# Row attention kernel: a rebuilt prologue and two moved GpSimd steps

## The chip, the cores and the metric

The kernel runs on one core of one Trainium2 chip. The metric is the device time of one execution in microseconds (us), from the median of several runs. The core has five instruction streams that run side by side and meet through semaphores: TensorE (PE: matrix products; PEld is its weight load), VectorE (DVE), ScalarE (ACT), GpSimd (POOL) and SyncE (SP, which here only issues DMAs; ACT issues a few as well). SPq and ACTq in the rows are DMA-issuing instructions of those two.

## The reference, cut to what matters

The input x has 256 x 256 positions of 256 channels. It is normalised over groups of 8 channels (32 groups, moments over all positions), then over the channels of each position with a weight and a bias; from that come q, k, v and a gate, 8 heads of 32. Each of the 256 columns i is one attention over its 256 rows. The result, gated and projected, is added to x.

```python
m = _gn(x)                                   # 32 groups, moments over the whole image
mu, var = mean(m, -1), mean(square(m - mu), -1)
m_norm = (m - mu) * rsqrt(var + EPS) * ln_w + ln_b
q, k, v = heads(m_norm @ wq.T), heads(m_norm @ wk.T), heads(m_norm @ wv.T)
gate = sigmoid(heads(m_norm @ wg.T + bg))
logits = einsum('bihqd,bihkd->bihqk', q, k) / sqrt(d)     # masked
o = einsum('bihqk,bihkd->bihqd', softmax(logits), v) * gate
out = x + transpose(o @ wo.T + bo)
```

## The kernel before, in words

**Prologue.** SP loads the five weights, small constants and the mask, and then x in 16 tiles of 4 MB (128 partitions x 8192 floats) into two buffers `xs`, each reload waiting until DVE has used the buffer (`s_stat_used`). DVE waits for all weights and constants, folds the layer norm's weight and bias into the weights, has PE transpose them, splits each into a rounded part `w_hi` and a rest `w_lo`, and only then runs `bn_stats` over the x tiles (L586; 32 groups a tile). After tile 16 it merges the statistics (`bn_aggr`, L594), PE averages over partitions in two steps, POOL makes the reciprocal root (L341, L342), DVE spreads scale and shift into rows. After that pair 0 and then pair 1 are prepared.

**A pair** is two columns i. Its chain: POOL scales and shifts x (`scale_x` L351, `shift_x` L357), DVE takes row statistics (L617, L624), POOL makes `row_rstd` (L365 adds eps, L367 takes the power) and normalises four blocks (`make_z`, L373), PE transposes (`zt`, L796), ACT and DVE split into `zt_hi`, `zt_lo`, PE computes q, k, v, g jobs (L804, L815) in two PSUM banks, ACT and DVE drain them into `stage_q`, `stage_k`; SP restacks q and k by 12 DMAs each (`stack_q` L245, `stack_k` L253), with a mask row (L258).

**A column c** of a pair (even: c = 2 pair, odd: c = 2 pair + 1): PE scores for the maxima (`run_sm` L853, four units), DVE maxima (L631), PE transposes them, a shift row goes by DMA into `qs` (`send_shift`, L477 on ACT); PE transposed scores (`run_st` L866, four units), ACT exponentials `exps` (L469, unit by unit), POOL `add_keys` (L404, twice a column), PE weighted sums and sums (L881, L896), DVE reciprocal, whose result goes out and comes back by DMA (`rsum_all`), DVE `gate` (L680), POOL `normalise` (L392, writes `og`), ACT `og_hi` (L485), POOL `og_lo` (L396), PE `out` job (L825), DVE drain into `xb`, which POOL has filled with x + bo (`add_bo`, L384), store.

**Order in the loop.** The order on every engine is written out by hand; `over_pairs` calls `body` for 128 pairs, two to a loop turn. Each body works on both columns of its pair and prepares pair + 1 and pair + 2. POOL's body is: `normalise` of the even column of the pair before, `make_rstd`, `og_lo` of that column, `make_z`, `add_keys` twice (even column), `normalise` and `og_lo` (odd column of the pair before), `scale_x`, `shift_x`, `add_keys` twice (odd column), `add_bo`. ACT ends its body with `og_hi` of the even column and the second k drain, and begins the next with `exps(c, 0)`. PE runs the second out job between unit 0 and unit 1 of the odd column's scores:

```python
run_st(c, 1, par, 0)
run_sm(c + 1, 0, next_half, 1 - par, 0)
run_job("out", 1, pair, -1, par)      # waits for og_lo of the odd column
run_st(c, 1, par, 1)
```

Ahead of the loop, PE runs all ten jobs of pair 0, the four units of column 0's maxima, the shift, and then the six zt, q and k jobs of pair 1, in this order; ACT and DVE drain in the same order.

## Time and profile before

| | |
|---|---|
| median of 3 runs | 4173.23 us (4171.88 to 4173.26) |
| profiled execution, its own time | 4171.68 us |
| its span, first to last instruction | 4169.9 us |
| busy, share of the span | PE 91%, weight load 77%, DVE 76%, ACT 44%, POOL 85% |
| granted TensorE clock, mean | 0.965 of full speed |
| chain that ended last, by engine | POOL 52%, issue 33%, then SP's queue and DMA with 4% each |

The rows of the timelines give start and duration in us, engine and line, output and input tile with their shapes, the number of instructions merged, and in brackets how long the engine sat idle before and who ended that. A busy share over the whole span mixes the prologue (the first tenth) with the loop.

### The profile page before, as it was taken

Reading aid. Unit: us, or ns where it says so; the run is one execution under the profiler, and the core shown is the slowest. Engines: PE = TensorE matmul, PEld = TensorE weight load, DVE = VectorE, ACT = ScalarE, POOL = GpSimd, SP = SyncE. Lnnn points to the kernel's source line nnn. Section 1 sums busy time; section 2 is a strip of 40 time slices with the busy share of each in tenths; the row PEclk is TensorE's granted clock in tenths of the full one; section 3 lists DMA queues with packets and bytes.
Section 4 is the critical chain, followed back from the end, with each engine's and each line's share of the span. In section 5 each row is a group of like instructions: output and inputs, shape, how many; then the busy total and the mean of one; then the engine's idle time right before and its main releaser. Section 6 shows DMA issues by size and latency. Waiting matters only on the chain.

```text
span 4169.9 us, 106026 instructions
## 1 busy us (share of the span) xinstructions
PE 3789.4 (91%) x36896; PEld 3219.0 (77%) x36896; DVE 3178.8 (76%) x6351; ACT 1838.9 (44%) x2305; POOL 3543.8 (85%) x2196
## 2 busy tenths in 40 slices
PE   0039999999999999999999999999999999999998
PEld 0027888888888888888888888888888888888886
DVE  7947777777777777777777777777777777777775
ACT  0004444444444444444444444444444444444443
POOL 0038999999999999999999999999999999999995
PEclk6559999999999999999999999999999999999998
DMA  7926666676767676767676766667676767676764
GB/s 301 365 49 176 180 180 184 177 187 172 187 175 187 173 189 173 188 173 188 173 187 177 185 180 179 185 175 189 171 186 175 189 172 188 174 188 174 188 170 124
DMA packets 439286, 764.39 MB, mean 183 GB/s; under 512 B 69452, under 2 KB 108492, under 8 KB 437196
## 3 DMA queue, kind: packets, MB, share of 16 engines
q1 hardware_dynamic: 394200, 742.98, 65.9%
q10 hardware_dynamic: 45056, 21.00, 1.9%
q8 instruction: 19, 0.31, 0.0%
q14 instruction: 11, 0.09, 0.0%
HBM read 272.70 MB, written 84.16 MB: 86 GB/s over the span
## 4 chain that ended last, share of the span: by engine, by line
POOL 52%; issue 33%; SPq 4%; DMA 4%; PE 3%; DVE 3%; POOLq 1%; DVEq 0%; ACT 0%; ACTq 0%
POOL key_sums L404 18%; POOL xn L373 11%; POOL og L392 7%; POOL xn L351 7%; POOL xb L384 6%; SPq L245 2%; DMA xs<-in_x_dram 2%; PE psum L804 2%; DVE gn_stats L586 1%; POOL row_rstd L367 1%; SPq L253 1%; DMA rsum_all<-rsum_rows 1%; POOL og_lo L396 1%; PE psum L853 1%; PE psum L866 0%
## 5 line engine op out<-in xcount | busy, mean ns | idle before, releaser
L631 DVE TENSOR_REDUCE neg_max<-psum 128x2 f32<-128x512 f32 x2048 | 1315.9, 685 | 223.3 <-PE psum L853 223.1
L404 POOL TENSOR_TENSOR key_sums<-probs 128x1024 f32<-128x1024 f32 x512 | 1220.6, 2396 | 202.6 <-ACT probs L469 202.6
L469 ACT ACTIVATE probs<-psum 128x1024 f32<-128x1024 f32 x1024 | 1049.0, 1024 | 558.0 <-PE psum L866 557.9
L866 PE MATMUL psum<-qs,ks 99*128 99x256 f32 x4096 | 680.8, 288 | 69.7 <-ACT probs L469 69.3
L853 PE MATMUL psum<-ks,qs 97*128 97x256 f32 x4096 | 658.7, 283 | 16.3 <-DMA ks<-stage_k 12.7
L485 ACT ACTIVATE og_hi<-og 128x512 fp32r<-128x512 f32 x256 | 161.7, 632 | 1111.8 <-POOL og L392 1111.8
L853 PEld LDWEIGHTS psum<-ks,qs 97*128 97x128 f32 x4096 | 597.6, 190 | 68.4 <-issue 8.3
L866 PEld LDWEIGHTS psum<-qs,ks 99*128 99x128 f32 x4096 | 560.1, 191 | 97.4 <-ACT probs L469 96.3
L373 POOL TENSOR_SCALAR xn<-xn,row_mv,row_rstd 128x256 f32<-128x256 f32 x512 | 619.7, 1226 | 0.0
L881 PE MATMUL psum<-probs,v 128*32 128x256 f32 x8192 | 499.1, 384 | 1.6 <-issue 1.2
L673 DVE RECIPROCAL rsum<-psum 128x128 f32<-128x128 f32 x256 | 243.6, 952 | 250.1 <-PE psum L896 250.1
L396 POOL TENSOR_TENSOR og_lo<-og,og_hi 128x512 fp32r<-128x512 f32 x256 | 329.4, 1287 | 107.0 <-ACT og_hi L485 97.2
L881 PEld LDWEIGHTS psum<-probs,v 128*32 128x32 f32 x8192 | 240.2, 110 | 182.2 <-issue 33.0
L351 POOL TENSOR_TENSOR xn<-xt,gn_scale_row 128x1024 f32<-128x1024 f32 x128 | 306.5, 2395 | 34.7 <-PE psum L796 33.4
L825 PE MATMUL psum<-w_hi_o,og_hi 128*128 128x256 f32 x1024 | 310.8, 303 | 25.9 <-POOL og_lo L396 16.6
L392 POOL TENSOR_TENSOR og<-og_raw,rsum_all 128x512 f32<-128x512 f32 x256 | 329.2, 1286 | 5.6 <-DMA rsum_all<-rsum_rows 4.8
L357 POOL TENSOR_TENSOR xn<-xn,gn_shift_row 128x1024 f32<-128x1024 f32 x128 | 307.3, 2401 | 10.0
L384 POOL TENSOR_TENSOR xb<-xb,bo_row 128x1024 f32<-128x1024 f32 x128 | 305.2, 2384 | 0.0
L815 PE MATMUL psum<-w_hi_v,zt_lo 128*128 128x256 f32 x1024 | 289.0, 282 | 0.0
L815 PE MATMUL psum<-w_lo_v,zt_hi 128*128 128x256 f32 x1024 | 288.9, 282 | 0.0
L815 PE MATMUL psum<-w_hi_v,zt_hi 128*128 128x256 f32 x1024 | 288.1, 281 | 0.1
L825 PE MATMUL psum<-w_lo_o,og_hi 128*128 128x256 f32 x1024 | 287.6, 281 | 0.0
(127 smaller groups left out, 7694.0 us busy)
## 6 DMA issues: line engine op xcount, KB each, us to landing
qs<-stage_q SPq DMA_DIRECT2D x1536, 128.0 KB, 2.4
ks<-stage_k SPq DMA_DIRECT2D x1536, 128.0 KB, 3.0
xs<-in_x_dram SPq DMA_DIRECT2D x16, 4096.0 KB, 12.2
xt<-in_x_dram SPq DMA_DIRECT2D x128, 512.0 KB, 4.1
xb<-in_x_dram SPq DMA_DIRECT2D x128, 512.0 KB, 3.7
rsum_all<-rsum_rows SPq DMA_DIRECT2D x256, 256.0 KB, 3.1
out_dram<-xb SPq DMA_DIRECT2D x128, 512.0 KB, 3.5
rsum_rows<-rsum ACTq DMA_DIRECT2D x256, 64.0 KB, 2.8
```

Of the source, the lines that this page charges most:

```text
L351: nc.gpsimd.tensor_tensor(xn[:, :, :], xt[:, :, :, :].rearrange("p q i c -> p (q i) c"), rows, ALU.mult)\
L373: last = nc.gpsimd.tensor_scalar(xn[:, r, :], xn[:, r, :], row_mv[:, r, 0:1], row_rstd[:, r:r + 1], ALU.subtract, ALU.mult)
L384: nc.gpsimd.tensor_tensor(rows, rows, bo_row[:, :].unsqueeze(1).to_broadcast([P, NQ * 2, C]), ALU.add)\
L392: nc.gpsimd.tensor_tensor(og[:, :, :], og_raw[:, :, :], rsum_all[:, b], ALU.mult).then_inc(s_og, 1)
L404: nc.gpsimd.tensor_tensor(key_sums[:, m, :, :], probs[:, m, 0, :, :], probs[:, m, 1, :, :], ALU.add)\
L469: nc.scalar.activation(probs[:, unit // 2, unit % 2, :, :].rearrange("p g q -> p (g q)"), st_psum.rearrange("p b n -> p (b n)"), ACT.Exp). ...
L631: nc.vector.tensor_reduce(neg_max[:, :, unit + 4 * h], sm_psum[:, h, :].rearrange("p (q k) -> p q k", q=NQ), X, ALU.max, negate=True).then ...
L815: last = nc.tensor.matmul(ps[:, q * HD:(q + 1) * HD], lhs, w[:, c, :], start=(n == 0), stop=(n == 5))
L825: last = nc.tensor.matmul(ps[:, q * C:(q + 1) * C], ogt[number][a][:, m, q * P:(q + 1) * P], w[:, m, :], start=(n == 0), stop=(n == 5))
L853: last = nc.tensor.matmul(sm_psum[:, h, q * S:(q + 1) * S], qs[par][0:ROWS_MAX, head, col * S + q * P:col * S + (q + 1) * P], ks[par][0:RO ...
L866: last = nc.tensor.matmul(st_psum[:, g // 2, (g % 2) * S:(g % 2 + 1) * S], ks[par][0:ROWS_ALL, 4 * m + g, col * S + k * P:col * S + (k + 1 ...
L881: last = nc.tensor.matmul(o_psum[32 * g:32 * g + 32, m * S:(m + 1) * S], vt[par][:, col, k, h:h + HEAD_DIM], probs[:, m, k, g, :], start=( ...
```

## The change

SP loads the x tiles first and into three buffers, the third of which lies over tiles that only the loop uses; weights, mask and `bo` follow between the tiles 4 to 10. DVE does `bn_stats` from the first tile on, with only two mask operations between. The weights are made by PE (transpose), ACT (copies, scaling, rounded part) and POOL (the rest) while DVE is at the tiles. For every tile POOL takes the deviations of the means from a pilot mean and squares them, and PE adds them up in PSUM over partitions and tiles, so that `bn_aggr` over all tiles goes away; the last steps work on 32 partitions x 1, and two matmuls spread scale and shift into rows. Pairs 0 and 1 are normalised by DVE instead of POOL (`normalise_x`, `normalise_rows`), ACT issues 6 of the first 12 `stack_k` DMAs, and the zt, q and k jobs of pair 1 are put between the units of column 0.

Three more edits reach into the loop. `make_rstd` gets one more POOL operation, `row_minus` = minus the mean, and `make_z` adds `row_minus` where it subtracted the mean. `normalise` of the even column moves from the head of the next POOL body to just ahead of `add_bo`, and `og_hi` of the even column from the end of ACT's body to behind `exps(c, 0)` of the next. Parts of the diff are left out at "...".

```diff
+        xs = nc.alloc_sbuf_tensor_at("xs", [P, STAT_BUFFERS, TILE], F32, offset=stack_at)
...
+            for j in range(STAT_TILES):
+                if j >= STAT_BUFFERS:
+                    sp.wait_ge(s_stat_used, j - STAT_BUFFERS + 1)
+                sp.dma_start(xs[:, j % STAT_BUFFERS, :], x_stat[j]).then_inc(s_stat_x[j % STAT_BUFFERS], 16)
...
+                elif 4 <= j < 8:
+                    load_weight("qkvg"[j - 4])
...
-            stack_k(0, 0, range(4))
+            stack_k(0, 0, (0, 1))
...
+            def moments(j):
...
+                means = gn_stats[:, j, :, :].rearrange("p g (h s) -> p g h s", s=3)[:, :, :, 1]
+                nc.gpsimd.tensor_tensor(tile_dev[b], means, pilot_row.unsqueeze(2).to_broadcast([P, GROUPS, 2]), ALU.subtract)\
+                         .then_inc(s_moments, 1)
+                pool.wait_ge(s_moments, 2 * j + 1)
+                nc.gpsimd.tensor_tensor(tile_square[b], tile_dev[b], tile_dev[b], ALU.mult).then_inc(s_moments, 1)
...
+            def weight_lo(i, n):
+                pool.wait_ge(s_w_hi, i + 1)
+                nc.gpsimd.tensor_tensor(w_lo[n][:, :, :], w_folded[:, :, :], w_hi[n][:, :, :].bitcast(F32), ALU.subtract)\
+                         .then_inc(s_w_lo, 1)
...
                 nc.gpsimd.tensor_tensor(row_rstd[:, :], row_mv[:, :, 1], ln_eps[:, :], ALU.add).then_inc(s_row_rstd, 1)
-                pool.wait_ge(s_row_rstd, 2 * pair + 1)
+                nc.gpsimd.tensor_tensor(row_minus[:, :], row_mv[:, :, 0], minus_one[:, :], ALU.mult).then_inc(s_row_rstd, 1)
+                pool.wait_ge(s_row_rstd, 3 * pair + 2)
...
-                    last = nc.gpsimd.tensor_scalar(xn[:, r, :], xn[:, r, :], row_mv[:, r, 0:1], row_rstd[:, r:r + 1],
-                                                   ALU.subtract, ALU.mult)
+                    last = nc.gpsimd.tensor_scalar(xn[:, r, :], xn[:, r, :], row_minus[:, r:r + 1], row_rstd[:, r:r + 1],
+                                                   ALU.add, ALU.mult)
...
             for pair in range(2):
-                affine(pair)
                 make_rstd(pair)
-                carry_rstd(pair)
-                make_z(pair)
             affine(2)
 
             def body(pair, half, par, first, left):
-                if not first:
-                    normalise(2 * pair - 2, 0)
...
                 add_keys(2 * pair + 1, 1)
+                normalise(2 * pair, 0)
                 add_bo(pair, half, par)
 
             over_pairs(pool, body)
-            normalise(LAST - 1, 0)
             og_lo(LAST - 1, 0)
...
+            def prepare_weight(i, n):
...
+                    nc.scalar.activation(w_tmp[:, :, :], halves, ACT.Copy).then_inc(s_w_raw, 1)
+                    act.wait_ge(s_consts_made, 2)
+                    factor = lnwq_col if n == "q" else lnw_col
+                    for k in range(NC):
+                        last = nc.scalar.activation(w_folded[:, k, :], halves[:, k, :], ACT.Identity, scale=factor[:, k:k + 1])
+                    last.then_inc(s_w_folded, 1)
+                act.wait_ge(s_w_folded, i + 1)
+                nc.scalar.activation(w_hi[n][:, :, :], w_folded[:, :, :], ACT.Copy).then_inc(s_w_hi, 1)
+
...
+            for kind, number in [("zt", 0), ("zt", 1), ("q", 0), ("q", 1), ("k", 0), ("k", 1)]:
+                drain_hi(kind, number, 0, 0)
+            act.wait_ge(s_drained["k"], 2)
+            for g in (2, 3):
+                for at, part in enumerate((0, 1, 0)):
+                    dst = ks[0][32 * at:32 * at + 32, :, :].rearrange("p (m g) t -> p m g t", g=4)[:, :, g, :]
+                    act.dma_start(dst.bitcast(F32), stage["k", part][32 * g:32 * g + 32, :, :].bitcast(F32))\
+                       .then_inc(s_stack[0][g], 16)
+            drain_hi("g", 0, 0, 0)
+            drain_hi("g", 1, 0, 0)
+            drain_hi("zt", 0, 1, 1)
+            drain_hi("zt", 1, 1, 1)
+
+            for g in range(4):
+                act.wait_ge(s_stack[0][g], 96)
+            drain_hi("q", 0, 1, 1)
+            drain_hi("q", 1, 1, 1)
             send_shift(0, 0, 0)
-            for kind, number in [("zt", 0), ("zt", 1), ("q", 0), ("q", 1), ("k", 0), ("k", 1)]:
-                if (kind, number) in (("q", 0), ("k", 0)):
-
-                    for g in range(4):
...
                 exps(c, 0)
+                if not first:
+                    og_hi(c - 2, 0)
                 exps(c, 1)
...
-                og_hi(c - 1, 0)
...
-            dve.wait_ge(s_stat_used, STAT_TILES)
-            for g in range(GROUPS):
-                last = nc.vector.bn_aggr(gn_part[:, g, :], gn_stats[:, g, :, :].rearrange("p j s -> p (j s)"))
...
+            dve.wait_ge(s_moments_summed, STAT_TILES)
+            nc.vector.tensor_copy(gn_square[by_group, :], psum[by_group, 7, 64:65])
+            link(nc.vector.tensor_copy(gn_dev[by_group, :], psum[by_group, 6, 64:65]))
+            link(nc.vector.scalar_tensor_tensor(gn_var[by_group, :], gn_dev[by_group, :], gn_dev[by_group, 0:1],
+                                                gn_square[by_group, :], ALU.mult, ALU.subtract))
+            nc.vector.tensor_scalar(gn_var[by_group, :], gn_var[by_group, :], 0.0, -1.0, ALU.min, ALU.mult).then_inc(s_gn_var, 1)
...
+            def normalise_x(pair):
...
+                nc.vector.tensor_tensor(xn[:, :, :], xt[:, :, :, :].rearrange("p q i c -> p (q i) c"),
+                                        gn_scale_row[:, :].unsqueeze(1).to_broadcast(rows), ALU.mult).then_inc(s_affine, 1)
+                dve.wait_ge(s_affine, 2 * pair + 1)
+                nc.vector.tensor_tensor(xn[:, :, :], xn[:, :, :], gn_shift_row[:, :].unsqueeze(1).to_broadcast(rows), ALU.add)\
+                         .then_inc(s_affine, 1)
+
...
+            def normalise_rows(pair):
+                dve.wait_ge(s_row_rstd, 3 * pair + 3)
+                for r in range(NQ * 2):
+                    last = nc.vector.tensor_scalar(xn[:, r, :], xn[:, r, :], row_minus[:, r:r + 1], row_rstd[:, r:r + 1],
+                                                   ALU.add, ALU.mult)
...
+            dve.wait_ge(s_gn_scale_kept, 1)
+            normalise_x(0)
+            row_statistics(0)
+            row_aggregate(0)
+            normalise_rows(0)
+            drain("zt", 0, 0, 0)
+            drain("zt", 1, 0, 0)
+            normalise_x(1)
+            row_statistics(1)
+            row_aggregate(1)
+            drain("q", 0, 0, 0)
+            drain("q", 1, 0, 0)
+            normalise_rows(1)
+            dve.wait_ge(s_mask_stored, 16)
+            drain("k", 0, 0, 0)
+            drain("k", 1, 0, 0)
+            drain("v", 0, 0, 0)
+            drain("v", 1, 0, 0)
+            drain("zt", 0, 1, 1)
+            drain("zt", 1, 1, 1)
+            maxes(0, 0)
+            maxes(0, 1)
+            drain("q", 0, 1, 1)
+            maxes(0, 2)
+            drain("q", 1, 1, 1)
+            maxes(0, 3)
             split_shift(0)
+            drain("k", 0, 1, 1)
+            drain("k", 1, 1, 1)
...
+            def transpose_weight(i, n):
...
+            def bias_of(i, n):
...
+            def sum_moments(j):
...
+                for h in range(2):
+                    nc.tensor.matmul(psum[0:GROUPS, 6, 64:65], tile_dev[b][:, :, h], mean_weight[:, :],
+                                     start=(j == 0 and h == 0), stop=(j == STAT_TILES - 1 and h == 1))
+                for h in range(2):
+                    nc.tensor.matmul(psum[0:GROUPS, 7, 64:65], tile_square[b][:, :, h], mean_weight[:, :],
+                                     start=(j == 0 and h == 0), stop=False)
+                    last = nc.tensor.matmul(psum[0:GROUPS, 7, 64:65], gn_stats[:, j, :, 2 + 3 * h], m2_weight[:, :],
+                                            start=False, stop=(j == STAT_TILES - 1 and h == 1))
...
-            for unit in range(4):
-                run_sm(0, 0, 0, 0, unit)
+            run_job("zt", 0, 0, 1, 0)
+            run_job("zt", 1, 0, 1, 0)
+            run_sm(0, 0, 0, 0, 0)
+            run_sm(0, 0, 0, 0, 1)
+            run_job("q", 0, 0, 1, 0)
+            run_sm(0, 0, 0, 0, 2)
+            run_job("q", 1, 0, 1, 0)
+            run_sm(0, 0, 0, 0, 3)
             run_shift(0)
-            for kind, number in [("zt", 0), ("zt", 1), ("q", 0), ("q", 1), ("k", 0), ("k", 1)]:
+            run_job("k", 1, 0, 1, 0)
 
```

## Rows read from the trace of the kernel before

**Rows 1.** Page: chain that ended last, shares by engine

```profile
POOL 52%; issue 33%; SPq 4%; DMA 4%; PE 3%; DVE 3%; POOLq 1%; DVEq 0%; ACT 0%; ACTq 0%
```

**Rows 2.** Timeline of POOL, one period of the loop

```profile
1050.04 1.30 POOL L396 TENSOR_TENSOR og_lo<-og,og_hi 128x512 fp32r<-128x512 f32 x1 [0.74 <-ACT og_hi L485]
...
1059.92 2.38 POOL L404 TENSOR_TENSOR key_sums<-probs 128x1024 f32<-128x1024 f32 x1 [1.38 <-ACT probs L469]
...
1065.84 0.20 POOL L365 TENSOR_TENSOR row_rstd<-row_mv,ln_eps 128x4 f32<-128x4 f32 x1
1066.12 1.03 POOL L367 TENSOR_TENSOR row_rstd<-row_rstd,minus_half 128x4 f32<-128x4 f32 x1
1067.22 1.28 POOL L396 TENSOR_TENSOR og_lo<-og,og_hi 128x512 fp32r<-128x512 f32 x1
...
1080.03 1.29 POOL L396 TENSOR_TENSOR og_lo<-og,og_hi 128x512 fp32r<-128x512 f32 x1 [0.74 <-ACT og_hi L485]
```

**Rows 3.** Timeline of PE, the same period

```profile
1051.44 0.38 PE L825 MATMUL psum<-w_hi_o,og_hi 128*128 128x256 f32 x1
...
1065.03 0.64 PE L866 MATMUL psum<-qs,ks 99*128 99x256 f32 x4
```

**Rows 4.** Line L825, 500 to 4100 us: idle before it, us, times

```profile
  POOL og_lo L396: 26.4, 101
```

**Rows 5.** Waits of PE, 500 to 4100 us: total us, times, longest

```profile
PE psum L866 <- ACT probs L469: 61.1, 119, 0.5
```

**Rows 6.** Timeline of ACT: the same period, and the last pair

```profile
1065.91 0.63 ACT L485 ACTIVATE og_hi<-og 128x512 fp32r<-128x512 f32 x1 [5.02 <-POOL og L392]
...
1067.02 1.01 ACT L469 ACTIVATE probs<-psum 128x1024 f32<-128x1024 f32 x1
...
4127.79 0.63 ACT L485 ACTIVATE og_hi<-og 128x512 fp32r<-128x512 f32 x1 [6.02 <-POOL og L392]
```

**Rows 7.** Timeline of DVE in the prologue: first operation, first two tiles, last tile

```profile
13.78 0.69 DVE L556 TENSOR_TENSOR w_tmp<-w_nat_q,lnb_row 128x512 f32<-128x512 f32 x1 [13.78 <-DMA mask_bias<-in_L_conv_msa_mask_dram]
...
36.14 20.98 DVE L586 BATCH_NORM_STATS2 gn_stats<-xs 128x256 f32 x64
...
208.69 10.54 DVE L586 BATCH_NORM_STATS2 gn_stats<-xs 128x256 f32 x32 [1.14 <-DMA xs<-in_x_dram]
```

**Rows 8.** Busy time by stretch; after the counts: PEclk, DMA share, GB/s

```profile
12.00:30.00 18.00, 5.49 (x28) 5.34 (x28) 14.27 (x26) 0.00 (x0) 0.00 (x0) 1.00 1.01 433
81.30:104.40 23.10, 0.00 (x0) 0.00 (x0) 21.08 (x64) 0.00 (x0) 0.00 (x0) 0.50 0.90 363
```

**Rows 9.** Chain that ended last, in order of time, prologue

```profile
196.32 12.22 DMA xs<-in_x_dram
...
219.27 14.45 DVE gn_part L594 x32
233.77 0.65 PE psum L774 x2
...
236.32 0.30 POOL gn_var L341
...
243.46 2.35 POOL xn L351
...
251.72 4.83 POOL xn L373 x4
256.59 1.98 PE psum L796 x8
...
266.64 5.24 PE psum L804 x12
...
290.57 2.47 DMA ks<-stage_k
...
317.38 0.48 PE psum L866 x4
```

**Rows 10.** Timeline of SP's DMA issues, pair 0's q

```profile
273.46 7.84 SPq L245 DMA_DIRECT2D qs<-stage_q  x12
```

More of the change, by code:

```diff
@@ L66, in build_msa @@
         minus_half = sb("minus_half", [P, 4])
+        minus_one = sb("minus_one", [P, 4])
         pool_carrier = sb("pool_carrier", [P, 1])
+        row_minus = sb("row_minus", [P, 4])
         ln_eps = sb("ln_eps", [P, 4])
@@ L224, in _, with load_weight @@
-            with sp.Fori(1, STAT_TILES // 2) as j:
-                for b in range(2):
-                    sp.wait_ge(s_stat_used, 2 * j + (b - 1))
-                    sp.dma_start(xs[:, b, :], x_stat[bass.ds(2 * j + b, 1)].rearrange("a p n -> (a p) n"))\
-                      .then_inc(s_stat_x[b], 16)
+            weights = {"q": wq, "k": wk, "v": wv, "g": wg, "o": wo}
+            def load_weight(n):
+                sp.dma_start(w_nat[n][:, :, :], weights[n].rearrange("(m p) c -> p m c", p=P))\
+                  .then_inc(s_weight_loaded[n], 16)
@@ L340, in _ @@
+            def weight_lo(i, n):
+                pool.wait_ge(s_w_hi, i + 1)
+                nc.gpsimd.tensor_tensor(w_lo[n][:, :, :], w_folded[:, :, :], w_hi[n][:, :, :].bitcast(F32), ALU.subtract)\
+                         .then_inc(s_w_lo, 1)
+            for j in range(STAT_TILES):
+                moments(j)
+                if 4 <= j < 8:
+                    weight_lo(j - 4, "qkvg"[j - 4])
+                elif j == 10:
+                    weight_lo(4, "o")
             pool.wait_ge(s_gn_var, 1)
-            link(nc.gpsimd.tensor_scalar(gn_var[:, :], gn_var[:, :], GN_EPS, None, ALU.add))
@@ new lines, in keep_bias @@
+            def keep_bias(i, n):
+                act.wait_ge(s_w_bias, i + 1)
+                if n == "v":
+                    nc.scalar.activation(bv_row[:, :], psum[:, 5, 256:256 + HD], ACT.Copy).then_inc(s_bias, 1)
+                    return
+                src = psum[:, 5, NM * i:NM * (i + 1)]
+                if n == "g":
+                    for m in range(NM):
+                        last = nc.scalar.activation(bias[n][:, m:m + 1], src[:, m:m + 1], ACT.Identity,
+                                                    bias=bg_half[:, m:m + 1], scale=0.5)
+                    last.then_inc(s_bias, 1)
+                else:
+                    nc.scalar.activation(bias[n][:, :], src, ACT.Copy, scale=SCALE if n == "q" else 1.0).then_inc(s_bias, 1)
@@ L538, in _ @@
             over_pairs(act, body)
+            og_hi(LAST - 1, 0)
             store_rsum(LAST, 1)
@@ L567, in _ @@
-            link(nc.vector.tensor_scalar(keep[:, :, :], mask_bias[:, :, :], 0.0, None, ALU.is_gt))
-            nc.vector.tensor_scalar(mask_bias[:, :, :], keep[:, :, :], -MASKED, MASKED, ALU.mult, ALU.add).then_inc(s_w_folded, 1)
-            for n, name in enumerate("qkvgo"):
-                dve.wait_ge(s_w_transposed, n + 1)
-                ps = psum[:, n, :].rearrange("p (k n) -> p k n", k=NC)
-                link(nc.vector.tensor_copy(w_tmp[:, :, :], ps))
-                link(nc.vector.tensor_copy(w_hi[name][:, :, :], w_tmp[:, :, :]))
-                link(nc.vector.tensor_tensor(w_lo[name][:, :, :], w_tmp[:, :, :], w_hi[name][:, :, :].bitcast(F32), ALU.subtract))
@@ new lines, in _ @@
+            pe.wait_ge(s_stat_used, 1)
+            nc.tensor.matmul(psum[:, 6, 0:GROUPS], mean_mat[:, :], gn_stats[:, 0, :, 1], start=True, stop=True)
+            nc.tensor.matmul(psum[0:GROUPS, 6, 32:33], gn_stats[:, 0, :, 1], mean_mat[:, 0:1], start=True, stop=True)\
+                     .then_inc(s_pilot, 1)
+            pe.wait_ge(s_consts_loaded, 48)
+            for j in range(STAT_TILES):
+                sum_moments(j)
+                if 4 <= j < 8:
+                    transpose_weight(j - 4, "qkvg"[j - 4])
+                    bias_of(j - 4, "qkvg"[j - 4])
+                elif j == 10:
+                    transpose_weight(4, "o")
+                elif j == 12:
+                    pe.wait_ge(s_mask_made, 1)
+                    pe.wait_ge(s_bias, 4)
+                    for a in range(MT):
+                        for q in range(NQ):
+                            last = nc.tensor.transpose(psum[:, 5, a * S + q * P:a * S + (q + 1) * P],
+                                                       mask_bias[:, q, a * P:(a + 1) * P], ident[:, :])
+                    last.then_inc(s_w_transposed, 1)
```

279 lines of the change are left out of this document (160 added, 119 removed).

## The prediction

> **What bounds it now.** I read the chain that ended last first: POOL has 52% of it, no other engine more than 4% [rows 1]. "Issue" is time between one instruction and the next; in the loop it lies mostly between POOL's. So POOL's timeline comes next. From one odd-column og_lo to the next are 29.99 us, one pair [rows 2]. POOL idles twice in it: 0.74 us before og_lo, where og has to go to ACT and come back, and 1.38 us before the last key_sums, for ACT's exponentials. Is that second wait part of a closed circle, or slack? From the start of that key_sums (1059.92) to the end of the next odd og_lo (1081.32) POOL runs without a pause but the 0.74: 21.40 us. From the end of an og_lo (1051.34) to the next key_sums (1059.92) are 8.58 us: PE's out job starts 0.1 us after og_lo ends [rows 2, 3], then come the score units that stand behind it, then the exponential. The two pieces add up to 29.98, the whole period. I call this circle A. That PE really waits at its seam is seen in the idle time before L825: 26.4 us in 101 waits, 0.26 us each [rows 4].
>
> PE is close behind. It waits a second time in each pair, 0.51 us before unit 1 of the even scores (61.1 us in 119 waits [rows 5]): exps of unit 0 comes late, since ACT stands 5.02 us in og_hi until POOL has made og [rows 6]. Without both waits PE would need 29.99 - 0.51 - 0.26 = 29.22 us a pair.
>
> The prologue is a chain of its own: DVE starts at 13.78, finishes the weights at 36.14, the statistics at 219.27, z of pair 0 is ready at 256.55 (251.72 + 4.83), q of pair 0 starts at 266.64, the q restack at 273.46, and the first transposed scores at 317.38 [rows 7, 9, 10].
>
> **The change, part by part.** The sum is made against the profiled execution, 4171.68 us; the median of the runs is 1.55 above it.
>
> *Statistics.* A tile costs DVE 20.98/2 = 10.49 us when its data is there [rows 7]. With two buffers 14 tiles take from 57.12 to 219.27, 11.58 each: a load lands 12.22 us after its issue [rows 9], longer than DVE works on the other tile, and the engines rest in between, 363 GB/s at a share of 0.90. With two loads under way, 12 to 30 us, they moved 433 GB/s [rows 8], which is 9.7 us for 4.19 MB. The weights behind them add some 1.7 MB, 4 us over the whole stage, at most 0.6 us to a tile: still under 10.49. So the third buffer turns the stage over to DVE. The first load is now SP's first instruction: landing at about 13.2 (12.22 and 1 us of start), 16 x 10.49 = 167.8, two mask operations of at most 0.69 each [rows 7], gaps: the end is at 182.4 instead of 219.27, **-36.9**. The Trainium skill, DMA: Bandwidth & Descriptors, section Where 436 GB/s comes from, lets HBM-to-SBUF transfers be bound by the HBM side at some 358 GB/s a core; by it a tile would take 11.7 us and a third buffer would bring nothing. The trace disagrees for one core at work, 433 GB/s over 18 us [rows 8].
>
> The weights cost nothing on this path as long as 10.49 us a tile cover ACT's four copies (0.6 each, as og_hi [rows 6]), POOL's w_lo (1.28, the shape of og_lo) and moments, and PE's transposes: some 2 to 3 us on each engine. Without cover they would cost what they do now, 36.14 - 13.78 = 22.4.
>
> *From the last tile to scale rows.* Now 219.27 to 243.46, 24.2 us, of it 14.45 bn_aggr [rows 9]. In its place: two small POOL operations (0.20 to 0.3 each and a hand-over, 0.9); six f32 matmuls on PE, twelve instructions, where two took 0.65 [rows 9]: between 0.65 and 3.9, I take 1.5, as they follow each other without a wait; four small DVE operations, 0.9; eps 0.30 and a power of one element, between 0.20 and the 1.03 of four elements [rows 2], with hand-overs 1.0; two row matmuls and two copies, 1.9; waits 0.8. Sum 7.0, **-17.2**, bounds -14 to -19.
>
> *Pair 0.* Two POOL passes of 2.35 become DVE passes. 512 elements take DVE 0.69, so 1024 at most 1.38, I take 1.22: -2.3. The four z operations go from 4.83 to at most 4 x 0.35 = 1.4 on DVE: -3.5; row_minus adds 0.2. **-5.6**.
>
> *zt of pair 0.* 256.55 to 266.64, 10.1 us now, though the work is 1.98 of transposes [rows 9], one ACT and one DVE drain of 0.6 to 0.7. In between DVE stood behind pair 1's row statistics, and ACT started its first instruction of all. In the new order both drains follow at once, and ACT has long worked: 3.5, **-6.6**. The 4.5 us of normalise_x and statistics of pair 1 that now follow on DVE lie under the q jobs (5.24 [rows 9]); if they don't fit, up to 1 us comes back.
>
> *Restack and first column.* The last k piece lands at 290.57 + 2.47 = 293.04, 19.6 after the q restack began. New: 12 DMAs in 7.84 [rows 10], the mask 0.8, 6 of k at 0.65 = 3.9, landing 2.47: 15.0, since ACT sends the other six meanwhile. From there to the first transposed scores 24.3 us pass now; zt, two of the four q and k jobs of pair 1 (2.6 each) and their drains leave that stretch or go under the shift row's DMA, about 10: 14.3 left. 43.9 becomes 29.3, **-14** (-5 if the jobs only trade places).
>
> Prologue together: **-80**.
>
> *row_minus in the loop.* One more POOL operation of 128x4, the shape of L365: 0.20 us. It stands in circle A, between key_sums and og_lo. Start to start L365 and L367 lie 0.28 apart, with a hand-over [rows 2]; that is the upper bound. The lower one is given by og_hi: exps of unit 0 can begin when the scores of 1065.03 + 0.64 are there, so og_hi behind it ends at about 1065.7 + 1.01 + 0.63 = 1067.3, and og_lo, now at 1067.22, could start at 1067.35 at the earliest, +0.13. I take 0.20 for 125 bodies: **+25**, bounds +16 to +35. The Trainium skill, Perfetto Trace Analysis, section GPSIMD Engine Instruction, calls spans of this engine unreliable and times them from start to start; by that the term would be at most the +35.
>
> *normalise before add_bo.* Both stay in circle A, so it costs and saves nothing there; og_raw and rsum_all of the even column are wanted 2.4 us earlier. This is covered by the wait that POOL has just had for the same column pair's exponentials; uncovered it costs what is missing, us for us.
>
> *og_hi behind exps.* ACT's 5.02 us stall goes, exps(c, 0) comes about 1.3 us sooner and PE's 0.51 wait vanishes. But PE then only arrives earlier at the out job and waits 0.26 + 0.51 + 0.2 there for og_lo. Circle A doesn't contain the removed wait: gain 0 in the loop. In the last pairs, where no z is made and POOL isn't the bound, ACT's 6.02 us stall [rows 6] is on the path: **-3**, between 0 and -6.
>
> *make_z with add.* POOL's add of 1024 elements, 2.38, subtraction of 512, 1.28, and multiplication all run at one rate [rows 2, 9], so the operation doesn't set it. tensor_scalar is the slow form, 4.83/4 = 1.21 for 256; the other one of the trace, one add on 32 elements, took 0.30 [rows 9], where 0.18 + 32 x (1.21 - 0.18)/256 = 0.31 lies on the line of make_z. I take 0; the other bound is the tensor_tensor rate, 0.7, which would take 2 us from circle A.
>
> Sum: 4171.68 - 80 + 25 - 3 = 4113.5; with 1.55, **4115 us** as the median.
>
> **Rivals.** *z is faster.* If (add, mult) runs faster than (subtract, mult) by 0.25 us or more, circle A falls under PE's own 29.22 and the loop is PE's: 29.2 to 29.5 a pair, against 30.19 forecast. At 29.35: 125 x 0.84 = 105 less, **4010**. For it: tensor_scalar is so far from the tensor_tensor rate that its form must matter. Against it: the 0.30 row.
>
> *PE's wait sets the period.* If not A but the late exponential is the tightest circle, the removed 0.51 is gained: 125 x (0.51 + 0.20) = 89 less, **4026**. For it: 119 waits in 120 pairs. Against it: PE still has 0.26 to spare behind it at the out job, in 101 pairs.
>
> *The third buffer brings nothing.* If loads stay at 11.58 a tile, or three loads under way share the engines so that the first lands late, the stage ends 16 us later: **4131**. For it: 363 GB/s through most of the stage; against it the 433 with two loads.
>
> *Slower than before: og_lo waits for og_hi.* og_hi now stands behind exps(c, 0). If that exponential doesn't start before 1067.02 as now, og_hi ends at 1068.7, og_lo starts 1.5 us late in circle A: 125 x 1.5 = 188, in place of row_minus' 25: **4278**. From 0.66 us a pair (83/125) it eats the whole prologue. For it: og_lo follows the power with no slack at all. Against it: what held the exponential was ACT's og_hi, and the scores are there at 1065.7.
>
> **How the numbers follow.** Forecast 0.54 (own range 4090 to 4135: prologue +-12, row_minus, the tail), z faster 0.26, PE's wait 0.09, the buffer 0.05, og_lo late 0.06. The range 3995 to 4140 holds nearly all of the forecast, the buffer and the PE case and most of "z faster". Faster by over 0.2% (8 us, about what a measurement of this kernel can tell from no change): all but the last, 0.93; the last gives 0.06 slower, and 0.01 lies between.
>
> **What would show it.** Statistics end near 182 with no idle time of DVE before the tiles; scale rows 7 us later; first transposed scores near 237; z operations of the loop at 1.21; a pair of 30.2 us, PE without its wait for probs but with some 0.9 us before each second out job. Wrong if z's mean falls below 1.0, if POOL waits for og_hi before the even og_lo, or if DVE still waits for x tiles.

## The result and the profile after

The changed kernel takes 4041.24 us (median of 4 runs, 4038.05 to 4045.44), the kernel before 4173.24 (4171.88 to 4178.44): ratio 0.9683, 95% interval 0.9669 to 0.9696, 132 us less. The forecast was 4115, 58 less. The profiled execution of the changed kernel has a span of 4039.0 us.

**Prologue and loop apart.** POOL's og is made once for each of the 256 columns. Its first and last start part the span. These are the totals of line og on POOL, before and after (count, ns min/median/max, first and last start in us):

```profile
L392 POOL TENSOR_TENSOR og<-og_raw,rsum_all x256: 1260/1282/1307, 342.7 to 4159.4; 128x512 f32<-128x512 f32 x128
```

```profile
L468 POOL TENSOR_TENSOR og<-og_raw,rsum_all x256: 1262/1279/1300, 263.0 to 4028.5; 128x512 f32<-128x512 f32 x128
```

Up to the first og: 342.7 - 263.0 = 79.7 us less. From the first to the last, 127.5 pairs: 3816.7 against 3765.5, 51.2 less, 29.94 against 29.53 a pair. After the last og 10.5 us are left in both. The sum is 130.9, the difference of the spans. The prologue did what was forecast (-80); the loop with its tail was forecast 22 us longer (+25 and -3) and is 51 shorter.

**The prologue**, changed kernel, chain that ended last in order of time (start us, us, what), and below it the same stretch from the timelines of SP, ACT and PE:

```profile
13.13 10.55 DVE gn_stats L692 x32
...
140.68 41.79 DVE gn_stats L692 x128
...
188.38 1.24 DVE xn L724
...
194.37 1.39 DVE xn L733 x4
...
220.66 2.36 DMA ks<-stage_k
```

```profile
205.91 10.64 SPq L285 DMA_DIRECT2D qs<-stage_q  x12
...
209.09 5.60 ACTq L614 DMA_DIRECT2D ks<-stage_k  x6
...
236.71 0.74 PE L1053 MATMUL psum<-qs,ks 99*128 99x256 f32 x4 [1.13 <-DMA qs<-shift]
```

Read against [rows 7, 9, 10]: statistics begin at 13.13 and end at 140.68 + 41.79 = 182.47, where the forecast had 182.4; a tile takes the 10.55 that DVE needs. The first use of the scale row comes 5.9 us later (7.0). Pair 0's passes and z end at 195.76, 7.4 us after that start, where they took 13.1. The last k piece lands at 223.02, and the first transposed scores stand at 236.71 (forecast 237, before 317.38).

TensorE's clock has little part in the steps ahead of the restack. Before, TensorE stood idle from 60 to 220 us, and from 256 to 266 its granted clock was 0.50 of full speed (its 1.2 GHz level), from 266 to 272 still 0.54. In the changed kernel it is busy for 22.8 of the 122 us from 60 to 182, and from 195 to 205 it has 1.00 (2.4 GHz). Yet pair 0's transposes took 1.98 us [rows 9] and now take 1.96, the first q job 5.24 [rows 9] and now 5.00.

**The loop's z.** The line that was costed at no change, first in the changed kernel (count, ns min/median/max), then in the kernel before (a group: busy us, mean ns):

```profile
L449 POOL TENSOR_SCALAR xn<-xn,row_minus,row_rstd x504: 543/556/561, 240.4 to 3939.5; 128x256 f32<-128x256 f32 x168
```

```profile
L373 POOL TENSOR_SCALAR xn<-xn,row_mv,row_rstd 128x256 f32<-128x256 f32 x504 | 610.0, 1226 | 0.0
```

With (add, mult) in place of (subtract, mult) the same 128x256 operation takes 556 ns instead of 1226. Four stand in each pair: 2.7 us leave circle A.

**POOL, one period after**, which answers to [rows 2]:

```profile
2014.05 1.29 POOL L472 TENSOR_TENSOR og_lo<-og,og_hi 128x512 fp32r<-128x512 f32 x1 [0.17 <-ACT og_hi L556]
...
2020.50 2.39 POOL L480 TENSOR_TENSOR key_sums<-probs 128x1024 f32<-128x1024 f32 x1 [0.64 <-ACT probs L540]
2023.90 1.28 POOL L468 TENSOR_TENSOR og<-og_raw,rsum_all 128x512 f32<-128x512 f32 x1 [1.02 <-DMA rsum_all<-rsum_rows]
2025.92 1.29 POOL L472 TENSOR_TENSOR og_lo<-og,og_hi 128x512 fp32r<-128x512 f32 x1 [0.74 <-ACT og_hi L556]
```

POOL now has pauses that it did not have: 0.64 before the even column's key_sums, 0.17 before the even og_lo, and 1.02 before the odd og, where a DMA ends the wait. So circle A, in which POOL ran without a pause of this kind, no longer sets the period. What has taken its place stands in the chain of the same stretch:

```profile
2037.23 0.74 DVE stage_q L774
2038.15 0.74 SPq L298
2039.00 0.66 SPq L285
...
2047.03 0.41 SPq L278
2047.49 0.60 SPq L293
...
2049.63 3.64 DMA rsum_all<-rsum_rows
2053.34 1.27 POOL og L468
...
2055.36 1.30 POOL og_lo L472
2056.79 1.66 PE psum L1012 x12
...
2066.63 0.74 DVE stage_q L774
```

I call it circle C. When DVE has drained the second q job, SP issues the mask row's load (L298), twelve q pieces (L285), the store of a finished pair (L278) and three k pieces, all in turn, some 0.64 us each, and only then the load of the odd column's denominators. That load lands 3.64 us later; og, og_hi and og_lo follow, then PE's out job, the score units behind it and the next q job. From drain to drain are 29.40 us. PE's waits after, 420 to 3960 us, and the page's chain (shares of the span) say the same; compare [rows 1, 4, 5]:

```profile
PE psum L1012 <- POOL og_lo L472: 48.8, 94, 1.5
```

```profile
PE 36%; SPq 31%; DMA 12%; DVE 7%; POOL 7%; issue 7%; DVEq 0%; ACT 0%; POOLq 0%; ACTq 0%
```

PE's wait for the exponential, 119 times 0.5 us in [rows 5], is gone; 0.52 before the out job is left, and POOL, at 52% before, has 7%.

### The profile page after: what moved, and what is told of

It is laid out like the page before. It is cut to its first block, busy times and chain, and to the rows that moved or that the text cites. A ratio compares the mean times of both kernels' runs of the same rounds, so it can differ in the third digit from the quotient of the medians.

```text
span 4039.0 us, 106083 instructions
## 1 busy us (share of the span) xinstructions
PE 3781.5 (94%) x37116; PEld 3231.9 (80%) x37116; DVE 3129.1 (77%) x6294; ACT 1850.6 (46%) x2332; POOL 3229.0 (80%) x2352
## 4 chain that ended last, share of the span: by engine, by line
PE 36%; SPq 31%; DMA 12%; DVE 7%; POOL 7%; issue 7%; DVEq 0%; ACT 0%; POOLq 0%; ACTq 0%
SPq L285 21%; PE psum L991 15%; DMA rsum_all<-rsum_rows 10%; SPq L293 6%; PE psum L1040 6%; PE psum L1012 6%; PE psum L1053 5%; POOL og_lo L472 3%; POOL og L468 3%; DVE gn_stats L692 3%; SPq L298 2%; DVE stage_q L774 2%; SPq L278 1%; PE psum L1068 1%; DMA xs<-in_x_dram 1%
## 5 line engine op out<-in xcount | busy, mean ns | idle before, releaser
L1040 PE MATMUL psum<-ks,qs 97*128 97x256 f32 x4096 | 665.4, 285 | 10.2 <-DMA ks<-stage_k 7.3
L1053 PE MATMUL psum<-qs,ks 99*128 99x256 f32 x4096 | 668.6, 286 | 5.5 <-ACT probs L540 3.7
L1040 PEld LDWEIGHTS psum<-ks,qs 97*128 97x128 f32 x4096 | 597.5, 191 | 63.2 <-issue 9.4
L527 ACT ACTIVATE stage_k<-psum,bias_k 128x512 fp32r<-128x512 f32 x256 | 176.0, 688 | 538.1 <-PE psum L991 533.1
L788 DVE SCALAR_TENSOR_TENSOR xb<-psum,keep,xb 128x256 f32<-128x256 f32 x512 | 223.0, 477 | 86.7 <-PE psum L1012 86.7
L1012 PE MATMUL psum<-w_hi_o,og_lo 128*128 128x256 f32 x1024 | 289.1, 282 | 0.0
```

The source lines that it names most:

```text
L1012: last = nc.tensor.matmul(ps[:, q * C:(q + 1) * C], ogt[number][a][:, m, q * P:(q + 1) * P], w[:, m, :], start=(n == 0), stop=(n == 5))
L1040: last = nc.tensor.matmul(sm_psum[:, h, q * S:(q + 1) * S], qs[par][0:ROWS_MAX, head, col * S + q * P:col * S + (q + 1) * P], ks[par][0:RO ...
L1053: last = nc.tensor.matmul(st_psum[:, g // 2, (g % 2) * S:(g % 2 + 1) * S], ks[par][0:ROWS_ALL, 4 * m + g, col * S + k * P:col * S + (k + 1 ...
```

## The experiments

First the change was taken apart, then circle C. Ratios are to the kernel before on the same chip; "og to og" is the stretch of the profiled execution from the first og to the last, in us. Two kernels with the same loop code ("before, z by add" and "changed, steps not moved") differ by 8.9 us in it, so differences of that size mean nothing.

| kernel | median us | ratio, 95% interval | first og | og to og |
|---|---|---|---|---|
| before | 4173.24 | 1 | 342.7 | 3816.7 |
| changed | 4041.24 | 0.9683 (0.9669 to 0.9696) | 263.0 | 3765.5 |
| prologue alone | 4093.19 | 0.9807 (0.979 to 0.9823) | 264.2 | 3816.1 |
| prologue and moved steps | 4111.60 | 0.9853 (0.9836 to 0.9869) | 262.9 | 3834.1 |
| changed, z by subtract | 4125.83 | 0.9884 (0.9867 to 0.99) | 263.8 | 3844.1 |
| before, z by add | 4168.56 | 0.9985 (0.9976 to 0.9995) | 339.5 | 3817.7 |
| changed, steps not moved | 4088.72 | 0.9796 (0.978 to 0.9813) | 265.2 | 3808.8 |
| changed, og_hi alone moved | 4034.84 | 0.967 (0.9653 to 0.9686) | 264.7 | 3756.9 |
| changed, normalise alone moved | 4033.99 | 0.9668 (0.9652 to 0.9684) | 263.1 | 3762.8 |
| changed, two buffers | 4051.80 | 0.9715 (0.9699 to 0.9732) | 278.3 | 3756.6 |
| changed, denominators first | 4073.59 | 0.9767 (0.9751 to 0.9783) | 262.5 | 3796.3 |
| changed, mask load later | 4001.65 | 0.9595 (0.9579 to 0.9611) | 265.3 | 3723.1 |
| the same, store behind the load | 4056.76 | 0.9728 (0.9712 to 0.9744) | 261.7 | 3779.6 |
| the same, store behind all k | 3981.91 | 0.9544 (0.9528 to 0.956) | 263.3 | 3706.8 |

**z by subtract.** The changed kernel with the old form of z; row_minus is still computed, but not used in the loop.

```
-  tensor_scalar(xn, xn, row_minus, row_rstd, ALU.add, ALU.mult)
+  tensor_scalar(xn, xn, row_mv[.., 0:1], row_rstd, ALU.subtract, ALU.mult)
```

> The changed kernel, but the loop's make_z subtracts row_mv as before; row_minus is still made. Theory (the form of make_z is what made the loop quicker, 1.23 us to 0.56 us an operation): circle A is back at 29.99 + 0.15 us, so 125 x 0.57 = 71 more, 4112 us (4104 to 4122), z at 1.23 us, PE waits some 0.9 us for og_lo in each pair. Rival (the moved normalise and og_hi made it quicker): stays within 10 us of 4041.

Measured 4125.83, 4 us above the theory's range: undoing this one line costs 85 us, so the fast z is worth more than the whole gain of the loop. The kernel behaves as the forecast said it would with a slow z: PE waits before the out job (PE's waits, 500 to 3900 us), some 0.7 us each time, and POOL has 51% of the chain again.

```profile
PE psum L1012 <- POOL og_lo L472: 76.9, 112, 0.8
```

**What makes z fast.** Thirty operations of 128x256 in the idle time of POOL at the start of the changed kernel, three of each of ten forms.

```
+  for rep in range(3):
+      tensor_scalar(dst, src, one, half, ALU.subtract, ALU.mult)   # L391; L392 add, mult
+      tensor_scalar(dst, src, one, half, ALU.mult, ALU.add)        # L393; L394 mult, subtract
+      tensor_scalar(dst, src, one, None, ALU.subtract)             # L395; L396 add
+      tensor_scalar(dst, src, -1.0, -0.5, ALU.subtract, ALU.mult)  # L397; L398 add, mult
+      tensor_tensor(dst, src, src2, ALU.subtract)                  # L399; L400 add
```

> The changed kernel with 30 more POOL operations of 128x256 in the prologue, three of each form, while POOL waits for the first constants. Forecast of the price by form: two scalars from a tile, (subtract, mult) 1.23 us, (add, mult) 0.55; if subtraction is the slow operation, all forms with it are slow (one operation too, immediates too) and (mult, add) is quick; if it is the pair of operations that has a quick path, (mult, add) and the single ones tell which. tensor_tensor add and subtract 0.73 both. The time as the changed kernel's, 4041 within 8.

Groups of POOL by line (busy us and mean ns behind the bar):

```profile
L394 POOL TENSOR_SCALAR gt<-gt,minus_one,minus_half 128x256 f32<-128x256 f32 x3 | 3.7, 1234 | 0.3
L391 POOL TENSOR_SCALAR gt<-gt,minus_one,minus_half 128x256 f32<-128x256 f32 x3 | 3.7, 1224 | 0.3
...
L396 POOL TENSOR_SCALAR gt<-gt,minus_one 128x256 f32<-128x256 f32 x3 | 2.8, 925 | 0.3
...
L400 POOL TENSOR_TENSOR gt<-gt 128x256 f32<-128x256 f32 x3 | 2.2, 724 | 0.2
L393 POOL TENSOR_SCALAR gt<-gt,minus_one,minus_half 128x256 f32<-128x256 f32 x3 | 1.7, 558 | 0.3
L392 POOL TENSOR_SCALAR gt<-gt,minus_one,minus_half 128x256 f32<-128x256 f32 x3 | 1.7, 554 | 0.3
```

The fast forms are the pairs of add and mult, in either order: 554 and 558 ns. With a subtract in the pair it is 1224 and 1234. Where there is a single operation, add and subtract cost the same: in tensor_tensor 724 and 726 (subtract on L399), as the forecast had read, and in a tensor_scalar with one operation 925 and 929 (subtract on L395), more than the fast pairs of two. So in tensor_scalar it is the pair of operations that decides. The kernel with these thirty operations took 4034.30 us in its one run.

**z by add alone.** The kernel before with row_minus and the new z; prologue and order as before.

```
+  tensor_tensor(row_minus, row_mv[:, :, 0], minus_one, ALU.mult)
-  tensor_scalar(xn, xn, row_mv[.., 0:1], row_rstd, ALU.subtract, ALU.mult)
+  tensor_scalar(xn, xn, row_minus, row_rstd, ALU.add, ALU.mult)
```

> The kernel before with row_minus and make_z by add, nothing else of the change. Theory: z falls to 0.56 us, circle A to 27.5 us; what is left is the circle over og_hi and exps, which had 0.26 us a pair to spare, and SP's circle at 29.6, so the pair takes 29.6 to 29.75: 4173 - 125 x 0.3 = 4135 us (4120 to 4145). Rival (z's form matters nothing, row_minus costs 0.15 us a pair): 4192 us.

Measured 4168.56, not 4135: of 2.7 us in each pair nothing reaches the end. The stretch from og to og is as long as before. The first og comes 3.2 us earlier, of which 2.7 are the four z operations of pair 0 (4.83 us before [rows 9], 2.17 here). PE's waits, 500 to 3900 us: the one that circle A made, [rows 4], is almost gone, the other, [rows 5], is unchanged.

```profile
PE psum L870 <- ACT probs L473: 59.3, 113, 0.5
PE psum L829 <- POOL og_lo L400: 3.4, 9, 0.7
```

So a second circle lay right behind A. The chain that ended last in this kernel, in order of time, shows it:

```profile
2019.24 0.74 DVE stage_q L655
...
2032.04 3.35 DMA rsum_all<-rsum_rows
2035.45 1.28 POOL og L396
...
2050.11 2.26 POOL xb L388
2052.45 1.31 POOL og L396
...
2054.99 0.92 ACT probs L473
...
2079.16 0.74 DVE stage_q L655
```

It runs from a q drain over SP's issues to the odd og, through POOL's work up to add_bo (L388) and the even og, over ACT, which takes its exponential only behind og_hi, and then with PE to the q drain after next: 59.92 us for two pairs, 29.96 a pair against A's 29.99. I call it circle B.

**The moved steps, and row_minus.** Of the two moved steps normalise runs on GpSimd (POOL), og_hi on ScalarE (ACT). Four kernels with the new prologue. The prologue alone has the old order, the old z and no row_minus in the loop. The second adds the moved normalise and og_hi to it; the subtract kernel above adds row_minus to that. The changed kernel with the steps not moved has the old order and the fast z. The cuts below give the first and the last against the changed kernel.

```
 prologue alone                      steps not moved
-    normalise(2 * pair, 0)         -    normalise(2 * pair, 0)
     add_bo(pair, half, par)             add_bo(pair, half, par)
 (next body) + normalise(...)       (next body) + normalise(...)
-    og_hi(c - 2, 0)                -    og_hi(c - 2, 0)
 (old place) + og_hi(c - 1, 0)      (old place) + og_hi(c - 1, 0)
-    row_minus; z by add
+    z by subtract
```

> The changed prologue with the loop of before: no row_minus and subtraction in the loop's make_z, normalise and og_hi in their old places (pairs 0 and 1 keep row_minus). Forecast of the prologue: 4173 - 80 = 4093 us (4085 to 4100). If the prologue's gain were eaten by the first bodies of the loop: 4105 or more.

> The changed kernel with subtraction in the loop's make_z and without row_minus in the loop; normalise and og_hi in their new places. Against the run with row_minus and subtraction (4126): theory, row_minus costs circle A 0.15 us a pair, 19 us less: 4107 us (4100 to 4113), and what is left over the prologue alone (4093) is og_lo of the even column waiting for og_hi, some 0.1 us a pair. Rival (row_minus is hidden, the moved steps alone cost the 33 us): 4126 within 5.

> The changed kernel with normalise of the even column and og_hi back in their old places; make_z by add stays. Theory: z stays at 0.56 us, the pair takes 29.6 to 29.75, 4041 + 0 to 20 = 4050 us (4040 to 4062). Rival (the moved steps made the loop quicker): the pair is back at 30.0, 4041 + 125 x 0.42 = 4094 us.

The prologue alone gives 4093.19, the forecast's -80 to the microsecond; the loop stays as it was (3816.1). The moved steps on top of it cost 18 us (4111.60), though they take PE's wait for the exponential away. POOL in that kernel, even column:

```profile
2046.31 1.30 POOL L476 TENSOR_TENSOR og_lo<-og,og_hi 128x512 fp32r<-128x512 f32 x1 [0.24 <-ACT og_hi L560]
```

og_lo now waits 0.24 for og_hi, inside circle A: the slower rival's mechanism, at a sixth of its price; 18 us are 0.15 a pair, and where the rest of the 0.24 is hidden is not shown. With row_minus 14 us more (4111.60 to 4125.83), 0.11 a pair, where 0.20 was taken; the two intervals leave 14 +- 10. The fast z without the moved steps, 4088.72, gains only 4 over the prologue alone, and PE waits for the exponential again, as in circle B (61 us in 113 waits, 420 to 3820 us). Here my theory, that z's 85 us would nearly all come by themselves, fell, and the number of the rival came.

**Which of the two moved steps.** Each alone, with fast z and row_minus.

```
 og_hi alone:      normalise(2 * pair, 0) back to the start of the next body
 normalise alone:  og_hi(c - 1, 0) back ahead of the last k drain, before exps(c + 1, 0)
```

> The changed kernel with the even normalise back at the start of the next pair (behind add_bo); of the two moved steps only og_hi behind exps(c, 0) is left. Theory: circle B runs from key_sums over add_bo, normalise, og_hi to exps(c, 0) and the scores behind it; taking og_hi out of exps' way opens it, so this alone brings nearly all of what the two moves brought together (4088.7 without either, 4041 with both): 4041 to 4055. Rival (both moves are needed, since og_lo now waits for a late og): 4070 to 4090.

> The changed kernel with og_hi back ahead of exps(c, 0), behind the shift row; of the two moved steps only normalise ahead of add_bo is left. Theory: og is made 2.4 us earlier, so ACT's stall in og_hi shortens from 5 to about 2.6 us, which is more than the 0.5 us that PE waited for the exponential: circle B is shorter than SP's and this alone brings nearly all too: 4041 to 4055. Rival (both moves are needed, any stall of ACT there holds the scores): 4070 to 4090.

4034.84 and 4033.99: either is enough, as circle B says (the moved normalise takes add_bo's 2.4 us out of it, the moved og_hi ACT's hold), and both together bring no more than one. Both kernels lie some 7 us under their ranges and under the changed kernel; the intervals of the ratios overlap, so this is not shown to be a gain.

**Two buffers.** The changed kernel with `STAT_BUFFERS = 2`.

> The changed kernel with two x buffers instead of three. Theory (the third buffer keeps a load always under way): a tile takes 11.58 us as before, the statistics end 15 to 18 us later, at about 198: 4041 + 16 = 4057 us. Rival (loading first is all, the third buffer does nothing): within 4 us of 4041.

4051.80, 10.6 us more. Its first og comes 15.3 us later (278.3), and DVE idles 26.6 us for the x tiles where it idled 11.4: in the prologue the third buffer is worth about the 16 us that the forecast's rival would have lost. The profiled loop is 8.9 us shorter, no more than two equal loops differ.

**Does circle C set the period?** First the odd column's denominators are loaded ahead of all k pieces.

```
-    stack_k(pair + 1, 1 - par, (0,))
     load_rsum(2 * pair - 1, 1)
-    stack_k(pair + 1, 1 - par, (1, 2, 3))
+    stack_k(pair + 1, 1 - par, (0, 1, 2, 3))
```

> The changed kernel with one move on SP: the load of rsum_all for the odd column goes ahead of the three stack_k DMAs of block 0. Theory (SP's circle now sets the period: q drain, mask, 12 stack_q, store, 3 stack_k, rsum load, og, og_hi, og_lo, out job): that circle loses about 1.7 us (the three DMAs, less the wait for the reciprocal's store) and the loop is PE's, some 29.25 us a pair instead of 29.58: 4041 - 125 x 0.33 = 4000 us (3995 to 4020). Rival (PE or POOL set the 29.58 already, SP's queue merely fills the time): 4041 within 8 us.

A miss: 4073.59, 32 us slower. PE no longer waits for og_lo, but it waits for k (PE's waits, 420 to 3850 us):

```profile
PE psum L1038 <- DMA ks<-stage_k: 47.3, 107, 1.2
```

SP stands at its two denominator loads until the denominators are stored (134.2 us in 230 waits), and all twelve k pieces come behind the first of them. The next kernel leaves that order alone and moves only the mask row's load, 0.74 us, behind the q pieces; the one after it moves the store as well (the right-hand cut holds only what it has beyond the first).

```
-    load_mask(pair + 2, par)             -    store_out(pair - 2, par)
     stack_q(pair + 2, par)                    stack_k(pair + 1, 1 - par, (0,))
+    load_mask(pair + 2, par)                  load_rsum(2 * pair - 1, 1)
                                          +    store_out(pair - 2, par)
                                               stack_k(pair + 1, 1 - par, (1, 2, 3))
```

> The changed kernel, but SP issues the mask row's load (0.74 us and a gap of 0.1 in the changed kernel's trace) behind the twelve q restack DMAs instead of ahead of them. Theory: the changed loop's period of 29.58 us is SP's circle, from the q1 drain over mask, q restack, store, three k pieces and the odd column's denominator load to og, og_lo and PE's out job; 0.86 us less in it brings the period down to PE's own need of about 29.3: 4006 us (4000 to 4022). Rival (SP's issues stand on the path, but another circle lies right behind, as in the kernel with the denominator load first): 4035 to 4045, no gain.

> As the kernel with the mask load moved, and the store of the results also goes behind the odd column's denominator load: some 0.6 us more out of SP's circle. Theory: PE already sets the period at about 29.3, so the second step brings at most 5 us more: 4000 to 4020. Rival with SP's circle still the bound after the first step: another 0.6 x 124 = 70 us cannot come, but 20 to 35 less than the kernel with the mask alone.

With the mask alone 4001.65, as the theory had it (4006): circle C was the period, and 0.86 us less in it brings 0.33 a pair (from og to og). PE's wait for og_lo falls from 48.8 us to 3.9 (420 to 3850 us), and PE has 83% of the chain.

```profile
PE psum L1012 <- POOL og_lo L472: 3.9, 13, 0.4
```

With the store moved too, 4056.76: a second miss. SP's issues in the two kernels, mask alone first, with the starts of its next two q restacks:

```profile
2023.31 7.68 SPq L285 DMA_DIRECT2D qs<-stage_q  x12
...
2035.38 5.89 SPq L293 DMA_DIRECT2D ks<-stage_k  x9
...
2052.39 7.67 SPq L285 DMA_DIRECT2D qs<-stage_q  x12
...
2081.95 7.67 SPq L285 DMA_DIRECT2D qs<-stage_q  x12
```

```profile
2015.36 7.66 SPq L285 DMA_DIRECT2D qs<-stage_q  x12
...
2026.58 0.58 SPq L305 DMA_DIRECT2D rsum_all<-rsum_rows  x1
2027.44 0.41 SPq L278 DMA_DIRECT2D out_dram<-xb  x1
2027.91 6.51 SPq L293 DMA_DIRECT2D ks<-stage_k  x9
```

Both issue the same DMAs, but behind the denominators' load and the store nine k pieces take 6.51 instead of 5.89 (one of them 1.23 instead of 0.60), and the issue of the last k piece ends 19.06 us after that of the first q piece began, not 17.96. PE waits for the k pieces (420 to 3850 us), which is 35.6 of the 55 us lost:

```profile
PE psum L1040 <- DMA ks<-stage_k: 35.6, 70, 0.9
```

I call this circle E: q drain, all of SP's issues to the last k piece, its landing, and PE from the scores that read it to the next q drain. To see whether this or the late store as such did the harm, the last kernel puts the store behind all k pieces (the mask's load stays behind the q pieces). In its code the store stands directly ahead of the even column's denominator load, not behind it as its expectation says, and that load moves ahead of the residual's load.

```
-    store_out(pair - 2, par)
     stack_k(...); load_rsum(2 * pair - 1, 1); stack_k(...)
+    store_out(pair - 2, par)
+    load_rsum(2 * pair, 0)
     sp.wait_ge(s_stored[par], 16 * half + 1); load_residual(pair, half, par)
-    load_rsum(2 * pair, 0)
```

> As the kernel with the mask load behind the q restack (4001.65 us), and the store of the results goes behind the last k piece and the even column's denominator load instead of directly behind the odd column's. Theory: the kernel with the store directly behind that load was slow (4056.76) because its nine k pieces then take 6.28 to 6.65 us of issue against 5.82 to 5.89, and the last piece, which PE waits for, lands late; with the store behind them both orders are free of that, and PE sets the period: 3990 to 4008. Rival (a late store is itself the harm, since the residual's load waits for it and add_bo for that): 4035 to 4060.

3981.91: a late store does no harm, and PE waits nowhere between 420 and 3820 us. The gain went past the range. In the kernel with the mask alone the rows above give 29.08 and 29.56 us from q restack to q restack, and PE idled 7.2 us in 33 gaps ahead of L1040, the first scores that read the k pieces; those gaps are gone. Circle E in every second pair would explain it, but the profile puts only 0.2 us of that idle time on a k piece, so it is not shown; nor was the store measured apart from the even column's load. The page's chain, and SP's q issues five pairs apart:

```profile
PE 91%; DVE 3%; DMA 2%; SPq 2%; issue 1%; ACT 0%; POOL 0%; ACTq 0%; POOLq 0%; DVEq 0%
```

```profile
2042.32 7.68 SPq L285 DMA_DIRECT2D qs<-stage_q  x12
...
2187.99 7.68 SPq L285 DMA_DIRECT2D qs<-stage_q  x12
```

(2187.99 - 2042.32)/5 = 29.13 us a pair: PE's own need, which the prediction put at 29.22. This version beats both kernels, 4.6% under the kernel before and 1.5% under the changed one.

## Why the forecast was right in sign and wrong in size

**Prologue, right.** -80 forecast, -80.6 by the prologue alone. Its terms: statistics 182.4 and 182.47; to the scale row 7.0 and 5.9; pair 0 -5.6 and -5.7; zt 3.5 and 3.6 (195.76 to 199.34); the q restack to the last k landing 15.0 and 17.1, since SP's twelve q issues took 10.64 where they had taken 7.84 [rows 10]; from there to the first transposed scores 14.3 and 13.7. The misses of 1 to 2 us cancel; that the sum came out to the microsecond is luck, the mechanism is not. (Two slips of the sum don't matter: 43.9 to 29.3 is 14.6 and not 14, and the last line's terms give 4113.7.)

**make_z with add, wrong.** The failing step is "I take 0". The forecast held both bounds and chose by one row, an add of 32 elements in 0.30 us that lies on the line of make_z. That row was a single add, and a single add is a slow form too (925 ns at 256 elements with a scalar from a tile; the same line drawn to it gives 0.27 at 32); it said nothing about a pair. Measured, z takes 0.556 us and not 1.21, 2.7 us a pair. The prediction had named this as a sign of being wrong (z below 1.0), and a second sign came too: POOL waits for og_hi before the even og_lo, 0.17 us. What was true of tensor_tensor was carried over to tensor_scalar, where the experiment on forms shows more than a factor of two. The rival "z is faster" had the mechanism, and with 2 us a pair nearly the price.

**The rival had the floor wrong as well.** It let the loop fall to PE's 29.35 and gave 4010. Between A and PE lay B (29.96) and C (about 29.5). B is opened by the moved steps, so that z and moves together bring 52 us where z alone brings 4 and the moves alone cost 18; C was left, and with it 4041. "PE's wait sets the period" was refuted as it stood: with the wait gone and the slow z the kernel got slower. But the wait [rows 5] was not slack either. It was the seam of circle B, which measured 29.96 us with the fast z, 0.03 less than A. The forecast's "PE still has 0.26 to spare" hid this: PE's sum of waits is no measure of how far behind A the next circle lies.

**row_minus and the moved steps.** +25 forecast for row_minus and -3 for the moves; measured, with the slow z, 14 and 18, in sum 33 against 22. The moves were costed at 0 in the loop, but og_lo waits 0.24 us for og_hi there. With the fast z the moves bring 48 us (4088.72 to 4041.24), through circle B, and row_minus was not measured apart. Neither was the -3 of the tail.

**What stays open.** Why a tensor_scalar on GpSimd has fast and slow pairs of operations; why one k piece behind a denominator load and a store takes 1.23 us to issue; and what held every second pair of the kernel with the mask's load alone moved.

## What to carry to other kernels

When one circle fills a period to the hundredth, look for the second one before pricing a gain: walk back from every other wait of the engine that is nearly full, across the queues and over two periods if need be, and write down its length. An edit that brings nothing alone can bring 50 us with another, so price edits together, by circles, and not as a sum of terms. A queue that issues some thirty DMAs a period at 0.64 us each is a resource like an engine. In this kernel the order of issue decided some 60 us: the q pieces ahead of the mask's load brought 40, the store behind the k pieces, together with an earlier denominator load, 20 more, and one load ahead of all the pieces that PE waits for cost 32.

## What the hardware showed that was not expected

GpSimd, 128x256 f32 with two scalars from a tile: (add, mult) 554 ns, (mult, add) 558, (subtract, mult) 1224, (mult, subtract) 1234; a single add 925, a single subtract 929; with constants in the instruction (add, mult) 407 and (subtract, mult) 1080; tensor_tensor 724 to 726.

In the prologue, with DMAs issued by SP and ACT side by side, twelve q pieces took SP 10.64 us, 0.89 each, and ACT's six k pieces 5.60, 0.93 each, against 7.84 for twelve, 0.65 each, with SP alone [rows 10]. The slow ones come late: SP's pieces at 209.51, 210.15 and 210.84 took 0.60 to 0.65 though ACT was issuing, those from 211.49 on 1.01 to 1.46. The Trainium skill, Perfetto Trace Analysis, section DMA Instruction — HWDGE (DVE, Sync), has the time of a DMA instruction hold a wait for a descriptor generator that the issuing sequencers share. The trace agrees in part: from 211.84 to 214.7 pieces of both queues take 1.2 to 1.5, but SP's last q piece, at 215.32, took 1.23 when ACT's last issue was over. So the cause is not shown.
